# Narrow one-hots of the adjacency build made on GpSimd instead of VectorE

**Trace summary.** One profiled execution on the slowest core, in us unless ns is written; L12 is line 12 of the kernel. 1 busy time (PEld: TensorE's weight loads), 2 busy tenths in 40 slices (PEclk: granted clock), 3 DMA queues, 4 the chain that ended last, 5 costly groups with the idle time before them and its releaser, 6 DMA issues.

```text
span 3286.7 us, 70211 instructions
## 1 busy us (share of the span) xinstructions
PE 2115.2 (64%) x19708; PEld 1418.3 (43%) x19709; DVE 1937.9 (59%) x6961; ACT 882.0 (27%) x1954; POOL 1538.4 (47%) x1618
## 2 busy tenths in 40 slices
PE   0788888887541111111111899997988888888887
PEld 0333333876541111111110899995444444444443
DVE  2787888644655545555455766666555555555555
ACT  0566666402310000000000000002444444444443
POOL 3000000002777777777776000002777777777775
PEclk9999999887655555555555999996999999999999
DMA  0000000002111111111111000001323322222222
GB/s 27 1 0 0 0 0 0 3 3 66 20 21 19 19 19 20 20 20 19 19 19 17 2 2 2 2 2 35 54 52 52 53 52 53 52 51 53 52 51 39
DMA packets 201882, 81.66 MB, mean 25 GB/s; under 512 B 147752, under 2 KB 201368, under 8 KB 201760
## 3 DMA queue, kind: packets, MB, share of 16 engines
q0 software_dynamic: 50176, 38.64, 7.4%
q1 hardware_dynamic: 151584, 41.21, 6.0%
HBM read 73.17 MB, written 6.53 MB: 24 GB/s over the span
## 4 chain that ended last, share of the span: by engine, by line
PE 37%; POOL 27%; issue 22%; DMA 5%; DVE 5%; ACT 2%; SPq 1%; POOLq 0%; DVEq 0%; ACTq 0%
POOL scr L484 16%; PE psum L588 12%; POOL adj L496 12%; PE psum L536 7%; PE psum L544 5%; DMA scr<-msg_table,scr 2%; PE psum L583 2%; DMA adj<-node_table,adj 2%; PE psum L712 1%; PE psum L706 1%; PE psum L722 1%; PE psum L728 1%; ACT adj L803 1%; PE psum L715 1%; SPq L363 1%
## 5 line engine op out<-in xcount | busy, mean ns | idle before, releaser
L484 POOL DMA_INDIRECT scr<-msg_table,scr x784 | 756.6, 965 | 946.7 <-issue 936.6
L496 POOL DMA_INDIRECT adj<-node_table,adj x784 | 749.5, 956 | 715.6 <-issue 691.4
L636 PE MATMUL psum<-scr 128*128 128x48 bf16 x2352 | 128.3, 214 | 790.5 <-DVEq L1133 790.5
L636 PEld LDWEIGHTS psum<-scr 128*128 128x128 bf16 x2352 | 102.8, 116 | 818.8 <-DVEq L1133 818.7
L588 PE MATMUL psum<-scr,adj 128*128 128x144 bf16 x6600 | 414.5, 226 | 0.0
L588 PEld LDWEIGHTS psum<-scr,adj 128*128 128x128 f16 x6600 | 412.9, 98 | 0.0
L795 ACT ACTIVATE adj<-psum 128x312 f32 (+1 forms) x784 | 320.2, 432 | 168.4 <-PE psum L544 163.5
L536 PE MATMUL psum<-scr 128*128 128x312 f16 (+1 forms) x1568 | 342.0, 301 | 11.8 <-DVE scr L1000 7.1
L998 DVE TENSOR_SCALAR scr<-iota_code,scr 128x600 f16<-128x600 f16 x784 | 259.4, 373 | 93.5 <-PE psum L536 85.4
L544 PE MATMUL psum<-adj,identh 128*128 x784 | 246.7, 315 | 66.0 <-issue 64.2
L829 ACT COPY scr<-idx_msg 128x4 uint32 (+1 forms) x196 | 37.6, 194 | 910.7 <-PE psum L636 908.7
(11 more groups left out here) (216 smaller groups left out, 3093.1 us busy)
## 6 DMA issues: line engine op xcount, KB each, us to landing
adj<-rel_rows SPq DMA_DIRECT2D x196, 128.0 KB
scr<-msg_table,scr POOLq DMA_INDIRECT x784, 2.4
adj<-node_table,adj POOLq DMA_INDIRECT x784
adj<-in_edge_attr_dram SPq DMA_DIRECT2D x390, 16.0 KB
msg_table<-scr SPq DMA_DIRECT2D x25, 192.0 KB, 1.8
node_table<-adj SPq DMA_DIRECT2D x1, 600.0 KB, 4.9
x<-in_x_dram SPq DMA_DIRECT2D x1, 576.0 KB
out_dram<-x SPq DMA_DIRECT2D x2, 288.0 KB
```

The costliest lines, as they stand in the source:

```text
L484: pool.indirect_dma_start(out=GM[:, k, t * D:(t + 1) * D], out_offset=None, in_=msg_table, in_offset=bass.IndirectOffsetOnAxis(ap=IDX[:, k ...
L496: pool.indirect_dma_start(out=G3[:, k, t, 0:D], out_offset=None, in_=node_table, in_offset=bass.IndirectOffsetOnAxis(ap=IDX3[:, k, t:t + 1 ...
L636: last = nc.tensor.matmul(psum[:, 4 + k % 2, 0:D], lhsT=OH1[:, k % 2, t, :], rhs=GP[:, k % 2, t, j, :], start=(t == 0 and j == 0), stop=(t ...
```

**Old kernel.**

| what | value |
|---|---|
| median time of the runs | 3285.35 us |
| the profiled execution's own time, as its span | 3286.7 us |
| TensorE busy, whole span | 2115.2 us (64%) |
| VectorE busy, whole span | 1937.9 us (59%) |
| ScalarE busy, whole span | 882.0 us (27%) |
| GpSimd busy, whole span | 1538.4 us (47%) |
| GpSimd busy in 97 to 577 us (the build) | 0.00 us |
| granted TensorE clock in 97 to 577 us | 0.95 |

**Computes.**

```python
# layers 0 and 2 come down to sums over edges
deg = segment_sum(ones, dst, num_segments=N)
def prop(h):                       # enorm = dinv[src] * dinv[dst]
    return segment_sum(enorm[:, None] * h[src], dst, num_segments=N)
...
h = jnp.maximum(_layernorm(x, axis=-1), 0.0)
x = x + _L0_gnn_ref(src, dst, h)   # two propagations
x = x + _L1_gnn_ref(...)           # relational messages, gathered by edge
x = x + _L2_gnn_ref(...)           # ten propagations
x = x + _L3_gnn_ref(...)           # an MLP on each edge
```

**Modification.** In the build loop GpSimd makes the two OHR one-hots of each step. It copies the 56 row columns of a turn to a small tile of its own (R56) first, so that its one-hots have fixed operands. A new semaphore `s_ohr` counts its steps, and TensorE waits for both `s_oh` and `s_ohr`. VectorE makes only the two OHQ one-hots of a step.

```diff
         OHR = scr[:, o:o + RING * P // 2].bitcast(F16).rearrange("p (s c) -> p s c", s=RING)
+        o += RING * P // 2
+        R56 = scr[:, o:o + 2 * UNR]
...
+            pool.wait_ge(s_passes, 1)
+            pool.wait_ge(s_rowout, 7)
+            pool.wait_ge(s_ohr, 1)
+            turns = pool.value_load(passes[0:1, 0:1], min_val=0, max_val=N)
+            with pool.Fori(0, turns // WIN + 1) as p:
+                with pool.Fori(0, NH // UNR) as i:
+                    g = pool.snap(p * NH + i * UNR)
+                    pool.wait_ge(s_ohr, g + 1)
+                    nc.gpsimd.tensor_copy(R56, r_c[:, bass.ds(i * (2 * UNR), 2 * UNR)]).then_inc(s_r56, 1)
+                    pool.wait_ge(s_r56, pool.snap(p * (NH // UNR) + i) + 1)
+                    pool.sem_inc(s_mark, 1)
+                    for k in range(UNR):
+                        pool.wait_ge(s_used, g + k + 1)
+                        pool.sem_inc(s_mark, 1)
+                        for t in range(2):
+                            last = nc.gpsimd.tensor_scalar(OHR[:, (2 * k + t) % RING, :], iota_256[:, 0:P], R56[:, 2 * k + t:2 * k + t + 1], None, ALU.is_equal)
+                        last.then_inc(s_ohr, 1)
...
                         pe.wait_ge(s_oh, g + k + 2)
+                        pe.wait_ge(s_ohr, g + k + 2)
                         pe.wait_ge(s_land, e + (2 * k + 2))
...
-            for s in (s_code, s_oh, s_msg):
+            for s in (s_code, s_oh, s_ohr, s_msg):
                 dve.sem_inc(s, 1)
...
                         dve.wait_ge(s_used, g + k + 1)
                         for t in range(2):
-                            vec.tensor_scalar(OHQ[:, (2 * k + t) % RING, :], iota_code[:, :], code_c[:, bass.ds(i * (2 * UNR) + (2 * k + t), 1)], None, ALU.is_equal)
-                        for t in range(2):
-                            last = vec.tensor_scalar(OHR[:, (2 * k + t) % RING, :], iota_256[:, 0:P], r_c[:, bass.ds(i * (2 * UNR) + (2 * k + t), 1)], None, ALU.is_equal)
+                            last = vec.tensor_scalar(OHQ[:, (2 * k + t) % RING, :], iota_code[:, :], code_c[:, bass.ds(i * (2 * UNR) + (2 * k + t), 1)], None, ALU.is_equal)
                         last.then_inc(s_oh, 1)
```

More of the change, by code:

```diff
@@ L188, in gnn @@
         s_oh = sem("s_oh")
+        s_ohr = sem("s_ohr")
+        s_r56 = sem("s_r56")
         s_used = sem("s_used")
```

**Predicted.** The build was taken as bound by a 1.01 us read-modify-write circle a step; under exclusion GpSimd needs 17.9 against 17.1 us per 14 steps, 0.8 x 28 = 22 us more. Forecast 3308 us, 8 in 10 between 3279 and 3385.

**Outcome.** Slower: a run takes 2.7% more time than it did.

The kernel with the change takes 3372.54 us (median of four runs, 3367.15 to 3379.15) against 3286.28 us before (four runs here): a ratio of 1.0268, 95% interval 1.0249 to 1.0288. The ratio is estimated from all the runs and so isn't exactly the quotient of the two medians. The change makes it slower by about 86 us. The profiled execution's span went from 3286.7 to 3377.3 us.

What follows compares the result with a forecast made beforehand.

Steps and rivals of the forecast that it cites:

- What VectorE is relieved of lies off the path: Build loop: taking 2 x 248 ns of narrow one-hots from VectorE, three steps ahead, removes nothing from the path.
- Slower: Whole kernel: the change makes it slower, chance 0.56; predicted 22 us more, 3308 us.
- the sum: Build, each 14 steps: 17.2 us of steps plus about 0.7 us for GpSimd's half turn, 17.9 against 17.1 us.
- 128x128 f16 with one input, took 285 ns: GpSimd's nearest profiled operation, used to estimate its two narrow one-hots at 0.57 us a step.
- if the two engines run beside each other, GpSimd stays under the step's 1.01 us and the time stays: Build step: beside VectorE's two wide one-hots GpSimd needs about 0.7 us with waits; same time, chance 0.37.
- The strongest other way that was named: Build: engines overlap fully, GpSimd keeps three steps of lead, the time ends not slower, at 3285 us.
- Exclusion between the engines: Build step: GpSimd and VectorE exclude each other, adding VectorE's 0.66 us; held likelier than not.
- 0.57 + 0.66 = 1.23 us: Build step under exclusion: GpSimd's two narrow one-hots plus VectorE's two wide ones.
- 17.9 us of GpSimd's work against 17.1 us for 14 steps: Build under exclusion: GpSimd's 14 steps and half turn against 14 x 1.01 + 3.0 us; 22 us more over 28.

**Why the prediction was wrong.**

The main cause of the measured slowdown: two 128-column one-hots a step take GpSimd 1.29 us where the step needed 1.01 us, and its three steps of lead are too short to work through TensorE's stalls. Of the 1.29 us, 1.16 us are GpSimd's own pace. With only one of the two on GpSimd the kernel took 3287.98 us (1.0023 of before), with both 3372.54 us (1.0268).

- **What VectorE is relieved of lies off the path: right.** The build's pace was the read-modify-write of the window (what one step writes back the next one adds to), at 1.01 us a step, and VectorE stayed ahead of it. After the change VectorE waits for TensorE 269.7 us in place of 85.4 us, and nothing got faster. With the one-hots on GpSimd cut to 64 columns, so that GpSimd kept up, VectorE was relieved of the same work, and the kernel took 3283.72 us against 3280.22 us before: nothing was gained.
- **Slower was right, 22 us was not.** The forecast was 3308 us, 22 us more than before, and 86 us were lost. The time lay in the stated range, but the sum was about a quarter of the loss.
- **The step that failed first: "128x128 f16 with one input, took 285 ns", hence 0.57 us a step for two.** That row was another operation, a select with a fixed pattern. GpSimd's comparison against a column of scalars, which makes a one-hot, took 605 ns with VectorE's wide one-hots left out, and came each 0.58 us: 1.16 us a step. The select still takes 283 ns in the trace after, so the engine isn't slower; the two operations aren't alike.
- **So the next step fell too: if the two engines run beside each other, GpSimd stays under the step's 1.01 us and the time stays.** With no wide one-hot on VectorE at all the kernel was still slower by 1.41% (1.0122 to 1.0159). The strongest other way that was named, full overlap of the engines, would not have kept the time at 3285 us.
- **Exclusion between the engines: there, but mis-sized.** The whole 0.66 us of VectorE's two wide one-hots was added to GpSimd's step. They add about 0.13 us a step to GpSimd's two in the steady stretch (1.29 against 1.16), and 0.16 us averaged over the build (518.5 against 456.1 us busy in 392 steps). GpSimd's make VectorE's longer (373 to 423 ns). With the wide ones left out the slowdown was 1.27 points less, of 2.68%: GpSimd was already over the step's 1.01 us, so what VectorE adds counts. The Trainium skill, "SBUF — State Buffer", Who interferes with whom, says that a VectorE operation in a two-port fast mode and a GpSimd operation shut each other out for a whole instruction. The traces agree that the two engines hinder each other, but over a step GpSimd pays 0.13 us, far less than the two wide operations' 0.66 us. No run here shows whether VectorE's wide ones run in such a mode. Two errors met here: 0.57 + 0.66 = 1.23 us came close to the measured 1.29 us from two wrong terms.
- **The step that failed worst: 17.9 us of GpSimd's work against 17.1 us for 14 steps.** The sum assumed that GpSimd would work on while TensorE stalls to load its window positions into registers. In the trace it fills its ring of three steps and then waits, 28 times and 41.6 us in all, 1.5 us for each 14 steps. So the stalls add to its pace in large part, and 14 steps took 20.37 us (570.3 us / 28): 18.5 us of one-hots where the sum had 17.2, 1.5 us of waits where it had none, and about 0.4 us for the copy with its waits where it had 0.7. With a ring of twice the length the waits fell to 2.7 us, 14 steps took 18.5 us (first to last write-back 517.8 us / 28), and the ratio was 1.0113. There GpSimd works on through the stalls, as the sum assumed, and 18.5 us is near its 17.9.

What stays open: with one narrow one-hot on GpSimd 0.23% is left over (interval 0.13% to 0.34%). In the trace it lies in the build, which lasts 7.0 us longer than before, at a granted TensorE clock of 0.93 against 0.95. No run isolated the reason.

**What to carry to other kernels.**

Before work is moved to an idle engine, find the time of that very operation there; a row of another operation of the same shape was off by a factor of two. Compare the new pace with the step's period, here 1.01 us: one operation a step fitted and cost next to nothing, two didn't. A producer that is slower than the step pays for the consumer's stalls as well if its ring is shorter than the stall, so add what the ring can't hold, or lengthen the ring. Here a ring for seven steps in place of three took the slowdown from 2.68% to 1.13%.

**What the runs showed of the hardware.**

- GpSimd's tensor_scalar with a column of scalars, 128 x 128 f16, takes 590 ns at the least with VectorE's wide one-hots left out. For 64 columns it takes 431 ns at the least. VectorE needs 248 ns for 128 columns and 373 ns for 600. The Trainium skill, "GPSIMD Engine Reference", 3.1 Elementwise, gives about 1.8 cycles at 1.2 GHz as the best for an element; by that 128 columns would be an estimated 192 ns, 1.5 ns a column, and a fixed part. The measured slope, 2.5 ns a column, is steeper: this operation doesn't reach that best, and the measurement decides.
- How much VectorE hinders GpSimd depends on when they start. With one one-hot a step, begun together with VectorE's two wide ones, GpSimd's operation takes 0.80 us instead of 0.60; with two a step running on end, one comes each 0.65 us instead of each 0.58.
